# Layer 3 cross attention in a decoder kernel: the order of each engine's work within a batch's step rewritten

### What does this kernel compute?

```
q = x @ Wq + bq            # 112 x 256
k = ctx @ Wk + bk          # 375 x 256
v = ctx @ Wv + bv          # 375 x 256
s = q k^T / 4              # per head, 112 x 375
p = softmax(s)
o = p v                    # heads joined, 112 x 256
y = relu(o @ W1 + b1) @ W2 + b2
x = layernorm(x + y)
```

### What does the change do?

The order of the steps changes on every engine, and with it the rota of the bank pairs. Per step, PE now turns the maxima of its own batch at the start of the step instead of those of the next batch at the end of the one before; makes the queries of b+2 right after the first turned tile, and into OT instead of TL; turns the finished rows of batch b-2 (one step later than before, also into OT) after them; makes the perceptron's second product between the second turned tile and the third group of scores; puts the value rows before the third turned tile, and the keys before the fourth group of scores. ACT, DVE and POOL follow that order. The loop has one more step at its end. Of the four weight splits, DVE now does the first in the middle of step B-1 and three at its end; before, there were two at the end of step B-2 and two at the end of step B-1. The filler matmuls of the last steps change in number.

```diff
--- before.py
+++ after.py
@@ -86,14 +86,17 @@
         order = [("K", 0, 0)]
         for b in range(-1, B):
             for g in range(GROUPS):
-                if b + 1 < B:
-                    if g == 3:
-                        order.append(("V", b + 1, 0))
+                if b + 1 < B and g < 3:
                     order.append(("R", b + 1, g))
+                if b + 1 < B and g == 2:
+                    order.append(("V", b + 1, 0))
                 if b >= 0 and g < 3:
                     order.append(("T", b, g))
-            if b + 2 < B and b + 2 > 0:
-                order.append(("K", b + 2, 0))
+                if g == 3:
+                    if 0 < b + 2 < B:
+                        order.append(("K", b + 2, 0))
+                    if b + 1 < B:
+                        order.append(("R", b + 1, g))
         self.turn_of, self.turns = {}, []
         for use in order:
             for half in range(2 if use[0] in "RT" else 1):
@@ -1527,7 +1530,7 @@
                     wait_rows(pe, sub, b)
                     for m in range(2):
                         for k in range(2):
-                            mm = pe.matmul(TL[:, m * T:(m + 1) * T], wq[:, k, 128 * m:128 * m + 128],
+                            mm = pe.matmul(OT[:, m * T:(m + 1) * T], wq[:, k, 128 * m:128 * m + 128],
                                            xT[:, k, b * T:(b + 1) * T], start=(k == 0), stop=(k == 1))
                     mm.then_inc(cq_ready, 1)
 
@@ -1619,19 +1622,30 @@
                 wait_rows(pe, sub, B - 1)
                 q_in(0, 0)
                 filler(3)
-                for b in range(-1, B + 1):
+                for b in range(-1, B + 2):
                     p = b % 2
-                    now, ahead, far, back = 0 <= b < B, b + 1 < B, b + 2 < B, 0 <= b - 1
+                    now, ahead, far, back, two = 0 <= b < B, b + 1 < B, b + 2 < B, 1 <= b <= B, b >= 2
+                    if now:
+                        if two:
+                            pe.wait_ge(ln_dve, START + 3 * ln_unit(sub, b - 2) + 1)
+                        maxima(b)
                     if ahead:
                         scores(b + 1, 0, 1 - p)
                     if back:
                         if now:
                             pe.wait_ge(anm_done, at(sub, "n1", b, 1))
-                        if b >= 2:
-                            pe.wait_ge(xt_done, xt_at(sub, b - 2))
+                        elif two:
+                            pe.wait_ge(ln_dve, START + 3 * ln_unit(sub, b - 2) + 1)
                         output_rows(sub, b - 1)
                     if now:
                         scores_t(b, 0, p)
+                    if far:
+                        if b == -1:
+                            pe.wait_ge(cq_done, at(sub, "c1", 0, 1))
+                        q_in(b + 2, p)
+                    if two:
+                        filler(0 if now else 2)
+                        rows_t(sub, b - 2, p, OT)
                     if back:
                         output_columns(sub, b - 1)
                     if ahead:
@@ -1641,34 +1655,26 @@
                         hidden(b - 1)
                     if now:
                         scores_t(b, 1, p)
+                    if back:
+                        filler(0 if now else 3)
+                        project_out(b - 1)
                     if ahead:
                         scores(b + 1, 2, 1 - p)
-                    if back:
-                        filler(0 if now else 2)
-                        project_out(b - 1)
+                        value_rows(b + 1, 1 - p)
                     if now:
                         scores_t(b, 2, p)
-                    if ahead:
-                        value_rows(b + 1, 1 - p)
-                        scores(b + 1, 3, 1 - p)
                     if far:
                         keys(b + 2, p)
-                        if back:
-                            pe.wait_ge(ln_dve, START + 3 * ln_unit(sub, b - 1) + 1)
-                        elif not now:
-                            pe.wait_ge(cq_done, at(sub, "c1", 0, 1))
-                        q_in(b + 2, p)
                     if ahead:
+                        scores(b + 1, 3, 1 - p)
+                    if now:
                         if far:
                             pe.wait_ge(cq_done, at(sub, "c1", b + 2, 1))
-                        maxima(b + 1)
-                    if now:
+                        if two:
+                            pe.wait_ge(xt_done, xt_at(sub, b - 2))
                         values(b, p)
-                    if back:
-                        filler(0 if now else 4)
-                        if ahead:
-                            pe.wait_ge(anm_done, at(sub, "n1", b + 1, 1))
-                        rows_t(sub, b - 1, 1 - p)
+                    if b == B:
+                        filler(8)
 
             def quantised_weights():
 
@@ -2329,7 +2335,7 @@
                 def q_in(b, p):
                     act.wait_ge(cq_ready, at(sub, "c1", b, 1))
                     for m in range(2):
-                        ins = nc.scalar.activation(c_q[:, p, m, :], TL[:, m * T:(m + 1) * T], ACT.Identity,
+                        ins = nc.scalar.activation(c_q[:, p, m, :], OT[:, m * T:(m + 1) * T], ACT.Identity,
                                                    bias=w(sub, "bq")[:, m:m + 1])
                     ins.then_inc(cq_done, 1)
 
@@ -2365,23 +2371,25 @@
                 wait_weights(act, sub)
                 keys(0, 0)
                 q_in(0, 0)
-                for b in range(-1, B + 1):
+                for b in range(-1, B + 2):
                     p = b % 2
-                    now, ahead, far, back = 0 <= b < B, b + 1 < B, b + 2 < B, 0 <= b - 1
+                    now, ahead, far, back, two = 0 <= b < B, b + 1 < B, b + 2 < B, 1 <= b <= B, b >= 2
                     if now:
                         exps(b, 0)
+                    if two:
+                        rows_in(B + sub.base["row"], b - 2, OT)
+                    if far:
+                        q_in(b + 2, p)
                     if back:
                         hidden(b - 1)
                     if now:
                         exps(b, 1)
-                        exps(b, 2)
                     if ahead:
                         value_rows(b + 1, 1 - p)
+                    if now:
+                        exps(b, 2)
                     if far:
                         keys(b + 2, p)
-                        q_in(b + 2, p)
-                    if back:
-                        rows_in(B + sub.base["row"], b - 1)
 
             def quantised_weights():
                 act.wait_ge(wt_T, 3)
@@ -3246,32 +3254,36 @@
                 dve.tensor_copy(ones_k[:, :], c("ones")[:, 0:1].to_broadcast([128, KT]))
                 dve.memset(j_nm, 0.0).then_inc(anm_clear, 1)
                 dve.wait_ge(anm_clear, 3)
-                for b in range(-1, B + 1):
+                for b in range(-1, B + 2):
                     p = b % 2
-                    now, ahead, far, back = 0 <= b < B, b + 1 < B, b + 2 < B, 0 <= b - 1
+                    now, ahead, back, two = 0 <= b < B, b + 1 < B, 1 <= b <= B, b >= 2
                     if back:
                         output_in(sub, b - 1, cpv_done, at(sub, "c4", b - 1, 4))
+                    if now:
+                        maxima_in(b)
                     if ahead:
                         maxima(b + 1, 0)
+                    if two:
+                        rows_out(sub, b - 2, p)
                     if back:
                         output_normed(sub, b - 1)
                         output_columns(sub, b - 1)
                     if ahead:
                         maxima(b + 1, 1)
+                    if b == B - 1:
+                        split_weights(0, 0)
+                    if back:
+                        residual(sub, b - 1, 1 - p)
+                    if ahead:
                         maxima(b + 1, 2)
                     if back:
-                        residual(sub, b - 1, 1 - p)
                         stats(sub, b - 1, 1 - p, 0)
                     if ahead:
                         maxima(b + 1, 3)
                         maxima_split(b + 1)
-                    if back:
-                        rows_out(sub, b - 1, 1 - p)
-                    if ahead:
-                        maxima_in(b + 1)
-                    if b in (B - 2, B - 1):
-                        for j in range(2):
-                            split_weights(2 * (b - B + 2) + j, 2 * (b - B + 2) + j)
+                    if b == B - 1:
+                        for j in range(1, 4):
+                            split_weights(j, j)
 
             def split_rows(halves):
                 for u in halves:
@@ -3675,17 +3687,19 @@
 
                 wait_weights(pool, sub)
                 spread(0, 0)
-                for b in range(-1, B + 1):
+                for b in range(-1, B + 2):
                     p = b % 2
```

(8 more changed lines are left out.)

### What did one profiled run look like?

The page is one execution under the profiler, slowest core; times in us unless marked ns, Lnnn a source line. Parts: engine busy times, 40 slices in busy tenths (PEclk is TensorE's granted clock), DMA queues, the critical chain, the costliest instruction groups (busy, mean ns, idle before and its releaser), DMA issues.

```text
span 1816.5 us, 40004 instructions
## 1 busy us (share of the span) xinstructions
PE 1583.6 (87%) x14892; PEld 1303.5 (72%) x14892; DVE 910.8 (50%) x2316; ACT 681.3 (38%) x1611; POOL 409.2 (23%) x627
## 2 busy tenths in 40 slices
PE   7998998799977879987896889987977887899998
PEld 6875777579865657766785767766865665689897
DVE  3665878411116657776112553555433445366765
ACT  3334776223323346652232215542642443211110
POOL 2224776500014421102001234432111111000101
PEclk9998999999998999998898889998987999799999
DMA  5442000378841011102785000101001000023232
GB/s 203 152 157 109 28 26 22 112 281 301 307 170 31 1 55 40 28 15 105 275 298 179 1 31 27 39 15 47 1 16 58 27 27 1 24 93 107 80 116 67
DMA packets 41852, 166.76 MB, mean 92 GB/s; under 512 B 5984, under 2 KB 16864, under 8 KB 30176
## 3 DMA queue, kind: packets, MB, share of 16 engines
q1 hardware_dynamic: 39392, 159.14, 25.3%
q0 software_dynamic: 2304, 5.51, 1.0%
HBM read 140.22 MB, written 24.41 MB: 91 GB/s over the span
## 4 chain that ended last, share of the span: by engine, by line
PE 69%; DVE 11%; issue 8%; DMA 4%; POOL 4%; ACT 3%; SPq 1%; DVEq 0%; POOLq 0%; ACTq 0%
PE bank L1902 6%; PE bank L1915 6%; PE bank L1844 4%; PE bank L1327 4%; PE bank L1846 4%; PE bank L1845 4%; PE bank L1314 3%; PE bank L854 3%; PE bank L863 2%; DMA xrow<-slots 2%; PE bank L828 2%; PE bank L955 1%; PE bank L1557 1%; PE bank L1341 1%; PE bank L1297 1%
## 5 line engine op out<-in xcount | busy, mean ns | idle before, releaser
L3475 POOL TENSOR_TENSOR mv<-mv,cst 112x1 f32<-112x1 f32 x88 | 20.3, 231 | 636.3 <-DVE mv L2555 636.3
L2266 ACT ACTIVATE arena<-big,nm 112x375 f32<-112x375 f32 x256 | 143.9, 605 | 25.8 <-DVE nm L3166 15.9
L2474 ACT ACTIVATE htile<-bank,wup 128x128 f32<-128x128 f32 x280 | 79.7, 368 | 193.3 <-PE bank L1902 193.3
L1902 PE MATMUL bank<-xtile,wup 128*128 128x128 f32 x1120 | 132.9, 278 | 0.3 <-DVE xtile L3322 0.2
L1327 PEld LDWEIGHTS bank<-cst,arena 112*125 112x125 f32 x768 | 100.1, 196 | 44.5 <-issue 21.9
L1902 PEld LDWEIGHTS bank<-xtile,wup 128*128 128x128 f32 x1120 | 129.8, 194 | 1.0 <-DVE xtile L3322 0.9
L1915 PE MATMUL bank<-wdn,htile 128*128 128x256 f32 x560 | 126.3, 379 | 0.0
L3338 DVE COPY yrow<-bank 128x256 f32<-128x256 f32 x35 | 14.9, 425 | 217.6 <-PE bank L1915 217.6
L1327 PE MATMUL bank<-cst,arena 112*125 112x112 f32 x768 | 115.3, 289 | 8.3 <-POOL arena L3639 4.6
L1915 PEld LDWEIGHTS bank<-wdn,htile 128*128 128x128 f32 x560 | 103.9, 190 | 12.8
L3639 POOL TENSOR_SCALAR arena<-arena,c_lo 112x375 f32<-112x375 f32 x64 | 98.0, 1544 | 37.1 <-ACT c_lo L2270 37.0
(11 more groups left out here) (386 smaller groups left out, 3767.3 us busy)
## 6 DMA issues: line engine op xcount, KB each, us to landing
wup<-in_moe_up SPq DMA_DIRECT2D x35, 1028.0 KB, 7.3
wdn<-in_moe_dn SPq DMA_DIRECT2D x35, 1024.0 KB, 5.9
vspace<-in_ring SPq DMA_DIRECT2D x40, 512.0 KB, 4.0
ctxs<-parts SPq DMA_DIRECT2D x30, 564.0 KB, 3.8
slots<-mlpw SPq DMA_DIRECT2D x11, 1024.0 KB, 6.5
parts<-ctxs SPq DMA_DIRECT2D x8, 564.0 KB, 3.1
xrow<-slots SPq DMA_DIRECT2D x35, 128.0 KB, 4.9
slots<-yrow SPq DMA_DIRECT2D x35, 128.0 KB, 7.0
```

The source lines that it names most:

```text
L1902: mm = pe.matmul(bank[2 + 2 * (g % 2) + m // 4][:, m % 4 * ROWS:(m % 4 + 1) * ROWS], wup[:, g % 3, k * HID + 128 * m:k * HID + 128 * m + 1 ...
L2266: nc.scalar.activation(c_pr[:, g, j, :], c_sc[:, g % 2, j, :], ACT.Exp, bias=nm[:, p, h:h + 1], scale=-1.0).then_inc(cexp_done, 1)
L2474: ins = nc.scalar.activation(htile[:, g % 2, m, :], bank[2 + 2 * (g % 2) + m // 4][:, m % 4 * ROWS:(m % 4 + 1) * ROWS], func, bias=wup[:, ...
```

### What were the times without the change?

| what | before |
|---|---|
| time, median of 3 runs | 1808.83 us (1803.29 to 1812.72) |
| time of the profiled execution | 1818.36 us |
| its span | 1816.5 us |
| PE busy in the span | 1583.6 us (87%) |
| DVE, ACT, POOL busy | 910.8, 681.3, 409.2 us |
| first and last matmul of the scores (L1557) | 1365.4 and 1536.2 us |
| PE busy between 1400 and 1420 us | 16.99 of 20 us |
| first matmul of the next stage on the chain | 1579.24 us |

### What was predicted before the run?

TensorE was taken to bound the stage; 13 us from six full steps, roughly nothing at the start and 3 us at the end summed to 16 us saved, giving 1793 us, range 1781 to 1804.

### Did it help?

The kernel now needs 1.5% less time.

| | before | after |
|---|---|---|
| time, median | 1810.78 us (4 runs, 1803.29 to 1813.35) | 1779.73 us (4 runs, 1777.51 to 1786.67) |
| span of the profiled execution (its own time) | 1816.5 us (1818.36 us) | 1779.9 us (1781.73 us) |
| PE busy in the span | 1583.6 us (87%) | 1575.1 us (88%) |

The ratio is 0.9849, with a 95% interval of 0.9809 to 0.9890: the change makes the kernel about 27 us faster (1.5%; the interval allows 20 to 35 us). The two profiled executions differ by 36.6 us in span. Of that, 28.9 us lie in the stage that was changed; 6.6 us lie ahead of its first scores (1365.37 against 1358.81 us), where the programs are the same, and a second trace of the kernel before reached that point at 1352.28 us: that part is not the change's.

The account below looks back on a forecast made before the run.

Parts of the forecast that it names:

- the three waits: In a full step, TensorE stands 0.97 us after each of two turned tiles and 0.61 us for the queries: 2.55 us.
- the turned maxima: In a full step, VectorE reads them behind the outputs' copy, so the first turned tile comes some tenths later.
- the 13 us that the forecast took for six: In the full steps, covered waits save 2.2 us in each of six, 13 us.
- an open wait for the last maxima: At the start, step 0 now waits openly for these maxima and loses about 2 us.
- its covered exponentials: At the start, step 0's covered exponentials give back roughly the about 2 us lost there.
- weight splits moved away from the outputs' copy: At the stage's end, three of four splits fall in one place and one hides, 3 us saved.
- The way to a slower kernel: Gaps in the last steps leave the clock low into the feed-forward, giving 1820 us; chance of slower 0.05.

### Why was the forecast right in direction and too small?

The forecast was 1793 us with a range of 1781 to 1804; by the ratio the change brings 1808.83 us to 1781.5 us, just inside, and the median of 1779.73 us lies just below. It expected about 16 us; the gain is about 27 us (ratio 0.9849).

**The main cause.** TensorE bounds this stage, and the new order fills the waits in which it stood for ScalarE: the queries now run while the first tile's exponentials free a bank pair, and the perceptron's second product runs while the second tile's do. TensorE's work stays and its waits go: at an unchanged granted clock of 1.00 it is busy for 98.3 of the 101.1 us of five full steps, before for 99.1 of 114.5, and a full step takes 20.22 us in place of 22.91. With only these two moves undone in the changed kernel, the step took 23.21 us, the stage 207.7 us instead of 185.0, and the kernel 1799.74 us, 0.9948 of the time before: about two thirds of the gain by the times, and 22.7 of 25 to 29 us by the traces (some 1.5 us of that come from VectorE's order, which was left as changed). Undone one at a time, the product cost 1.48 us and the queries 1.52 us a step.

**The full step: the mechanism was right, the size a little low.** The forecast named the three waits (0.97, 0.97 and 0.61 us) and took 2.2 us of them, as the turned maxima, moved to the start of the step, were to delay the first tile by some tenths. They did not: from the last value to that tile it is 2.21 us now and was 2.25 us. The 0.14 us of issue behind each exponentials' wait went with it. The step is 2.69 us shorter. There are five such steps, and that their 13.4 us meet the 13 us that the forecast took for six is chance. It also read a row on the chain as time in which TensorE stands: behind the first tile the turned outputs ran beneath that row, and TensorE stood for 0.70 us there, but for another 0.50 us in front of the tile (0.32 now). Over whole steps it stood for 3.1 us before, not 2.7.

The Trainium skill, PSUM — Partial Sum Buffer, section "Engine vs sequencer instructions", states that matmuls start and complete in program order. The traces agree: with the perceptron's second product put back behind the third scores, it did not start during their 0.97 us wait, although it needed no exponential and the hidden rows that it needs were ready (at 1460.6 us; the scores began at 1461.8 us). The order of the program is what decides which work covers a wait.

**The start: here the forecast failed.** It had step 0 lose about 2 us by an open wait for the last maxima and win as much by its covered exponentials: nothing in sum. The open wait is there (2.4 us from the fourth scores to the turned maxima), but the stretch from the first scores to the second batch's first turned tile fell by 7.4 us, from 42.3 to 34.8. What the forecast left out is the clock: in the kernel before, TensorE was busy for 10.04 of 15 us in the first step, and the granted clock was 0.50, 1.2 GHz. Idle matmuls put into the waits of the kernel before, with no other change, kept it at 1.00 and brought the stretch to 35.7 us; putting the queries back to the step's end in the changed kernel brought back 0.50 and 42.0 us. A second trace of the kernel before has it too (0.50, and 43.6 us), so it does not hang on one execution. The sign of this was in the first trace already, where the first step took 26.1 us and its second and third groups of scores 1.61 us each, against 0.90 us in the later steps.

The Trainium skill, TensorE: Matmul & The Clock Gate, section "Part 1: The HAM clock gate", states that the lower clock is the default and that activity of the engine releases it. The runs agree: with useless matmuls in the waits the clock stayed at 1.00 where it had been 0.50.

**The end: the reason given did not show.** The forecast counted 3 us for weight splits moved away from the outputs' copy. With the splits put back where they were and all else as changed, the stage took 184.8 us, as without (185.0): the step from batch 6 to batch 7 grew by 3.9 us and the rest of the stage shrank by 3.3. That is one trace against one. The kernel before took 57.1 and 51.9 us from batch 6's first turned tile to the next stage in its two traces: behind the same splits the granted clock was 0.50 over 8 us in the first and 1.00 in the second. So some microseconds of the splits' own are neither shown nor ruled out. The end did get shorter, to 49.0 us; with the splits put back it took 49.7 and with both moves undone 49.4 us (48.0 and 52.0 with the queries or the product alone), against 51.7, 51.9 and 57.1 us in three traces of the old order, so some 2 us of it may be the work of other edits. Which of them holds these, and the rest of the gain, about 9 us by the times, was not separated. The filler matmuls of the last steps are among these edits: their rows on the chain took 4.75 us there, before 1.73 us.

**The way to a slower kernel** that the forecast feared, a low clock carried into the next stage, did not come: the granted clock was 1.00 over the 20 us from 1543 us, and the next stage started at 1543.77 us. It was the kernel before that showed it, in its first trace: 0.55 over the 7 us from 1579 us, where its next stage started.

### What carries over to other kernels?

Where one engine bounds a stage and its program is run in order, look in the chain of waits for the rows of other engines, and put behind the producer some work that is ready and longer than the wait: here a step took 20.2 us with two such moves and 23.2 us without them (22.9 in the kernel before), with no work removed. Then read the granted clock of the first and last passes as well as of the steady ones: a wait there can cost the time of the matmuls around it a second time. And an order that is changed on one engine has to be matched on the others, as the residual in front of the maxima showed (about 0.4 us a step).

### What did the runs show of the hardware?

- The granted clock decided more of the start than the waits did: matmuls of no use, which kept it at 1.00 where it had been 0.50, made the start of the kernel before 6.6 to 7.9 us shorter, by which of its two traces one takes.
- The same program does not lose the clock in the same places every time: two traces of the kernel before took 33.16 and 28.48 us from the last batch's first turned tile to the next stage, with a granted clock of 0.50 and of 1.00 in the 8 us behind the first two splits, and their mean granted clocks over the whole run were 0.940 and 0.948 (1818.36 and 1801.79 us). A difference of some microseconds at one place of two single traces is not yet an effect; the full steps, 22.90 and 22.91 us in the two, are.
